# Latent experts: the split of the next expert's weights cut in three pieces, behind three of eight column blocks

## The diff under test

The split of an expert's weights becomes three pieces of 256 columns, which are the up part, the gate part and the down part. Pieces 0, 1 and 2 stand behind blocks 4, 5 and 6 of the expert before. TensorE waits for two pieces before an expert's first block, and for the third before its first down product. The first expert's weights are split in three pieces in a row. The loads wait for the same point as before, counted in pieces.

```diff
--- before.py
+++ after.py
@@ -695,6 +695,8 @@
     C_ALL = 2 * HID + HJ * LAT
 
     SPLIT_LAG, DOWN_LAG = 2, 4
+
+    PIECES, PIECE = 3, C_ALL // 3
     with ExitStack() as ctx:
         mem = Memory(nc, ctx)
         sb, sem = mem.sb, mem.sem
@@ -738,7 +740,7 @@
             with sp.Fori(1, E0 // 2) as pair:
                 e = 2 * pair
                 for i in range(2):
-                    wait_alone(sp, w_lo, e + i - 1, kept.passed)
+                    wait_alone(sp, w_lo, (e + i - 1) * PIECES, kept.passed)
                     wait_alone(sp, hid_ready, (e + i - 1) * HALVES, kept.passed)
                     load(sp, e, i)
 
@@ -804,12 +806,14 @@
                 dve.tensor_tensor(latp[1][:, part], kept.latent[:, part], whole(latp[0][:, part]),
                                   ALU.subtract).then_inc(lat_lo, 1)
 
-            def split_weights(e, i):
-
-                dve.wait_ge(w_loaded[i], (e - i) * 8 + 16)
-                dve.tensor_copy(wp[i][0][:, :], raw[:, i]).then_inc(w_hi, 1)
-                dve.wait_ge(w_hi, e + 1)
-                dve.tensor_tensor(wp[i][1][:, :], raw[:, i], whole(wp[i][0][:, :]), ALU.subtract).then_inc(w_lo, 1)
+            def split_piece(e, i, piece):
+
+                part = slice(piece * PIECE, (piece + 1) * PIECE)
+                if piece == 0:
+                    dve.wait_ge(w_loaded[i], (e - i) * 8 + 16)
+                dve.tensor_copy(wp[i][0][:, part], raw[:, i, part]).then_inc(w_hi, 1)
+                dve.wait_ge(w_hi, e * PIECES + piece + 1)
+                dve.tensor_tensor(wp[i][1][:, part], raw[:, i, part], whole(wp[i][0][:, part]), ALU.subtract).then_inc(w_lo, 1)
 
             def lo(n, m):
                 dve.wait_ge(hid_hi, n + 1)
@@ -826,14 +830,15 @@
                                       ALU.mult).then_inc(prod_ready, 1)
                     if m >= SPLIT_LAG or not starts(e):
                         lo(n - SPLIT_LAG, m - SPLIT_LAG)
-                    if m % HALVES == DOWN_LAG and not (last and m > HALVES):
-
-                        i = m // HALVES
-                        wait_count(dve, down_done, (e + i) * HALVES)
-                        split_weights(e + i + 1, (i + 1) % 2)
+                    i, piece = m // HALVES, m % HALVES - DOWN_LAG
+                    if 0 <= piece < PIECES and not (last and i == 1):
+                        if piece == 0:
+                            wait_count(dve, down_done, (e + i) * HALVES)
+                        split_piece(e + i + 1, (i + 1) % 2, piece)
 
             latent_lo(0)
-            split_weights(0, 0)
+            for piece in range(PIECES):
+                split_piece(0, 0, piece)
             for g in range(1, NG):
                 latent_lo(g)
             pair_of_experts(0)
@@ -876,8 +881,10 @@
                 for m in range(2 * HALVES):
                     n = e * HALVES + m
                     if m % HALVES == 0:
-                        pe.wait_ge(w_lo, e + m // HALVES + 1)
+                        pe.wait_ge(w_lo, (e + m // HALVES) * PIECES + 2)
                     up(n, m)
+                    if m % HALVES == DOWN_LAG:
+                        pe.wait_ge(w_lo, (e + m // HALVES) * PIECES + PIECES)
                     if m >= DOWN_LAG or not starts(e):
                         down(n - DOWN_LAG, m - DOWN_LAG)
 
```

## What the kernel has to compute

```python
xl = x2 @ Wdown.T                       # 2048 x 128
acc = jnp.zeros_like(xl)
for e in range(E):                      # 16 experts
    ye = xl @ rw1[e].T * _sqrelu(xl @ rwg[e].T) @ rw2[e].T     # hidden width 256
    acc = acc + w_dense[:, e:e + 1] * ye
out = shared + acc @ Wup.T
```

## The kernel as it stood

| what | value |
|---|---|
| median of three runs | 1224.68 us |
| the profiled execution's own time | 1221.72 us |
| span of its trace | 1220.0 us |
| busy share of the span: PE, DVE, ACT, POOL | 77%, 61%, 38%, 30% |
| copy of the weights (L810), 16 of them | shortest 560 ns, median 1656 ns, longest 1657 ns |
| starts of the four copies in 299 to 353 us | first 299.0, last 351.2 us |
| window 327.00 to 344.40 us: PE, DVE, ACT, POOL busy | 16.62, 13.18, 13.22, 13.30 us |
| granted clock of TensorE in that window | 1.00 |

### One profiled run, no edit

The page is one execution under the profiler, slowest core; times in us unless marked ns, Lnnn a source line. Parts: engine busy times, 40 slices in busy tenths (PEclk is TensorE's granted clock), DMA queues, the critical chain, the costliest instruction groups (busy, mean ns, idle before and its releaser), DMA issues. The chain is left out here.

```text
span 1220.0 us, 14536 instructions
## 1 busy us (share of the span) xinstructions
PE 941.4 (77%) x4163; PEld 731.3 (60%) x4165; DVE 738.3 (61%) x1251; ACT 458.9 (38%) x837; POOL 368.6 (30%) x305
## 2 busy tenths in 40 slices
PE   1256647689999999993997886975999699999920
PEld 1145535467777777772775774864777466776710
DVE  7878796647777777775542775858228333333335
ACT  2322313137777777773334562413332011111100
POOL 5300000007777777773000002004000122222145
PEclk9968778689999999996998997986999899999975
DMA  6110000021221222112001101022000498344458
GB/s 221 47 35 1 34 1 0 1 100 48 95 94 53 89 95 95 54 40 95 1 1 60 68 3 35 1 80 95 35 1 1 172 364 295 125 130 128 120 171 268
DMA packets 37254, 102.15 MB, mean 84 GB/s; under 512 B 5136, under 2 KB 6160, under 8 KB 34640
## 3 DMA queue, kind: packets, MB, share of 16 engines
q1 hardware_dynamic: 21152, 64.63, 14.5%
q0 software_dynamic: 6320, 20.71, 6.2%
q10 hardware_dynamic: 9744, 16.34, 3.6%
HBM read 80.82 MB, written 20.84 MB: 83 GB/s over the span
## 5 line engine op out<-in xcount | busy, mean ns | idle before, releaser
L758 POOL TENSOR_TENSOR expert_hid<-expert_prod,expert_gates 128x512 f32<-128x512 f32 x128 | 212.3, 1664 | 72.6 <-DVE expert_prod L825 71.6
L825 DVE TENSOR_TENSOR expert_prod<-up,expert_relu 128x512 f32<-128x512 f32 x128 | 88.2, 689 | 70.6 <-ACT expert_relu L787 70.6
L1959 POOL DMA_INDIRECT slot_rows<-xn_scratch,slot_token x47 | 44.7, 951 | 252.6 <-PE turn L2052 144.8
L2016 DVE COPY slot_y<-y 128x512 f32<-128x512 f32 x47 | 32.5, 691 | 131.1 <-PE y L2074 131.1
L782 ACT ACTIVATE expert_relu<-gate 128x512 f32<-128x512 f32 x128 | 76.7, 599 | 68.1 <-PE gate L61 68.1
L816 DVE TENSOR_TENSOR expert_hidp_lo<-expert_hid,expert_hidp_hi 128x512 fp32r<-128x512 f32 x128 | 95.9, 750 | 0.1
L2066 PE MATMUL up<-w_rt_up,slot_xt 128*128 x376 | 90.0, 383 | 0.0
L2074 PE MATMUL y<-w_rt_down,slot_mid_t 128*128 x188 | 88.4, 593 | 0.6 <-ACT slot_mid_t L1984 0.6
L586 PE MATMUL turn<-ident,xn 128*128 128x128 f32 x128 | 28.7, 399 | 75.2 <-DVE xnt_lo L480 42.2
L775 ACT ACTIVATE expert_hidp_hi<-expert_hid 128x512 fp32r<-128x512 f32 x128 | 80.1, 626 | 3.9 <-POOL expert_hid L758 1.9
L787 ACT ACTIVATE expert_relu<-expert_relu 128x512 f32<-128x512 f32 x128 | 79.7, 623 | 0.1
(11 more groups left out here) (322 smaller groups left out, 2474.3 us busy)
## 6 DMA issues: line engine op xcount, KB each, us to landing
expert_gates<-gate_scratch SPq DMA_DIRECT2D x16, 1024.0 KB, 5.8
y_scratch<-slot_y ACTq DMA_DIRECT2D x47, 256.0 KB, 2.0
w_rt_up<-in_wrt_up SPq DMA_DIRECT2D x16, 512.0 KB, 5.8
w_rt_down<-in_wrt_down SPq DMA_DIRECT2D x16, 512.0 KB, 7.8
expert_raw<-in_experts SPq DMA_DIRECT2D x16, 384.0 KB, 3.1
x_rows<-in_x SPq DMA_DIRECT2D x4, 1024.0 KB, 5.2
ctx_t<-in_ctx_t SPq DMA_DIRECT2D x4, 1024.0 KB, 5.1
ctx_raw<-in_ctx_t SPq DMA_DIRECT2D x4, 1024.0 KB, 4.8
```

Source lines behind the costliest of these rows:

```text
L758: pool.tensor_tensor(hid[:, m % 4], prod[:, m % 2], gates[:, i, g * GW:(g + 1) * GW], ALU.mult).then_inc(hid_ready, 1)
L825: dve.tensor_tensor(prod[:, m % 2], up_bank[m % 2][:, :], relu2[:, m % 2], ALU.mult).then_inc(prod_ready, 1)
```

## Timing with the edit

Slower: a run takes 1.3% more time than it did.

The changed kernel takes 1240.15 us (median of four runs, 1238.27 to 1241.29) against 1224.97 us for the kernel before (median of four runs too): a ratio of 1.0126, 95% interval 1.0098 to 1.0155. It is 15.2 us slower. The profiled execution has a span of 1238.8 us, at a mean granted clock of 0.902, the same as before.

The account below looks back on a forecast made before the run. TensorE was taken to bound the stage at 2.04 us a block; three steps of 3.0 us lose 2.1 us per expert against 1.1, so 15 experts add 15 us: 1239 us, range 1228 to 1246 in 8 cases of 10.

Parts of the forecast that it names:

- bound by TensorE at 2.04 us a block: Expert stage: TensorE's blocks come 2.04 us apart, eight make 16.3 us, and late prods lose 1.1 us per expert.
- counted from one prod's start: At each piece: GpSimd ends at 2.45 us, the copy at 2.6, next prod at about 3.0 instead of 2.04.
- The two banks: TensorE's waits for prod: two banks hide about 0.7 us of the lateness, taken off once from 2.9 us per expert.
- The sum itself: Per expert: 2.9 us late less 0.7 hidden, given as a loss of 2.1 us against 1.1 before.
- The third lateness: Prod of block 7 gates block 1 of the next expert, so the third delay reaches TensorE in full.
- The terms put at nearly nothing: First split in pieces changes well under 1 us; TensorE's added waits end long before it comes to them.
- The rival: GpSimd only slows the copy, in proportion to columns; 15 losses of 1.1 us vanish, about 1208 us; faster by over 0.5%: 0.13.
- the narrow reading: In the split, only the copy waits for GpSimd's end; a piece's subtraction just holds VectorE some 0.35 us.

## Looking back

### Why the prediction was right

The main cause: a piece of the split is ready for VectorE while GpSimd's multiplication runs, and cannot get past it. So the wait for GpSimd's end, 1.10 us of each first instruction of a piece (1386 ns in the loop against 285 with GpSimd idle), is paid three times per expert instead of once. An expert is eight blocks of TensorE at 2.04 us each, and what it takes beyond them is TensorE's loss: it went from 1.08 to 2.11 us. Fifteen experts make 15.5 us, and 15.2 were measured. With GpSimd's instruction cut to half its columns, and VectorE's work unchanged, the copy fell from 1.39 to 0.83 us, the loss to 0.45 us, and the stage by 25.9 us.

Point by point (`prod` is VectorE's multiplication of up by the square, for which TensorE waits two blocks later):

- The stage is bound by TensorE at 2.04 us a block, and what it loses comes from late prods. That held. The forecast counted from one prod's start: GpSimd ends at 2.45 us, the copy at 2.6, and behind a short subtraction the next prod comes at 3.0. In the kernel after, prod came three times 2.95 to 2.98 us after the last.
- The two banks that TensorE has for each product hide 0.7 us of lateness once, and not for each piece. That held: the three late prods add up to 2.78 us, and TensorE's blocks lost 2.12 us, so 0.66 us was hidden. TensorE never gets ahead again between two pieces, so only the first one finds slack.
- The sum itself has a slip. It says 2.9 us late less 0.7 hidden and calls that 2.1; it is 2.2, which would have made about 1.1 more for each expert and 1241 us. That 2.1 was met is owed in part to steps slightly under 3.0 us. The difference of 1.5 us is small beside the range.
- The third lateness, which falls into the next expert's first blocks, reaches TensorE in full. It did: that block started 2.97 us after the one before.
- The terms put at nearly nothing were small. The first expert's split, in pieces, took 2.09 us instead of 1.55, but TensorE stood 2.7 us for it instead of 3.0, since it needs only two pieces to start. Behind that the trace puts one wait down to the weights, of 1.1 us at 288.70 us, and there a prod ended later than they did (288.58 against 287.98 us).
- The forecast of 1239 us, in a range of 1228 to 1246, met a time of 1240.15.
- The rival, a copy slowed in proportion to its columns (1208 us), is ruled out by three numbers: a third of the columns still took 1386 of 1656 ns; the copy takes 1.10 us more in the loop than with GpSimd idle at 768, 384 and 256 columns alike; and the same copy shortened by just the 0.56 us that GpSimd's instruction lost.
- One step was right in its number and too narrow in its reason. The prediction let only the copy wait, and took the subtraction as free of GpSimd. With one copy of all columns and the subtraction alone in three pieces, the subtractions behind the second and third block took 1.51 us each, against 0.43 with GpSimd idle, and the kernel took 1234.2 us beside 1222.6 before. On the narrow reading it should have taken about 1216 us. So undoing the cut of the copy alone leaves 11.6 us of the 15.2: what counts is how many places of an expert's turn hold any such instruction. The number came out because the copy ahead of each subtraction had already sat out the wait, so that the narrow reading and the wide one give the same time for this change.

The Trainium skill, SBUF — State Buffer, section Who interferes with whom, says that VectorE and GpSimd share one pair of SBUF ports as an exclusive lock, held for the whole instruction; a VectorE copy in a two-port mode needs it, and so does an instruction with two inputs in SBUF when GpSimd reads SBUF. The traces agree: copies ended 0.15 us after GpSimd for 256 columns and 0.42 us after it for 768, and both the subtraction and a maximum in place of the copy waited in the same way. No run here looks at the ports themselves, and no trace names a copy's mode.

### What to carry to other kernels

Cutting a long instruction in pieces spreads its work, but not a wait that each piece meets anew. Before cutting, see whether the duration is work or a wait: compare it with the same instruction where the other engine is idle, and set its end against the other engine's end. Where it is a wait, put all such work into one place, as the kernel before does, or, which no run here tried, into a stretch in which the other engine is idle. With one, two and three places per expert this kernel lost 1.08, 1.59 and 2.11 us per expert.

### What the runs showed of the hardware

- A VectorE subtraction of two SBUF tiles, 424 to 426 ns for 256 columns when it does not meet GpSimd, had a median of 1507 ns in the kernel with one copy and three subtractions: it waits for GpSimd's instruction to end, as a copy does.
- Once GpSimd has ended, the held instruction needs its own time alone less about 0.14 us, whatever it is: 0.15 us for a copy of 256 columns (285 ns alone), 0.42 for one of 768 (560 ns), 0.27 for the subtraction (303.17 to 303.44 us; 424 ns). With the wait over, the columns cost what they always do.
- Not every VectorE instruction is held. `prod` reads one of its two inputs from PSUM; at 328.96 us it started while GpSimd's multiplication of 328.53 us ran, and took 0.69 us, as it does elsewhere. The low part of `hid`, with both inputs in SBUF and mostly 0.68 us long, took 1.19 us right behind it, at 329.57 us, and ended 0.56 us after GpSimd (328.53 + 1.67 = 330.20).
- The order counts, and GpSimd seems to wait too. Its multiplication of 512 columns took 1.28 us where no low part of `hid` had just started, and 1.67 us in the median. In the median case VectorE's low part of `hid` had started 0.16 us before it (319.48 and 319.64 us). Where that had started 0.24 us before it (315.40 and 315.64 us), it took 1.60. With 256 columns for GpSimd the same leads gave 1.12 and 1.04 us, against 0.73 alone. So what is added, 0.39 or 0.32 us, goes by the lead and not by the columns, as a wait for VectorE's end would. No run moved the low part to test it.
